# Adding the bias of a ternary feed-forward layer on GpSimd instead of by a product on TensorE

**Profile.** How to read it: one execution, slowest core, us unless ns; L and a number is a source line. 1 busy time by engine, 2 the same in 40 slices (tenths; PEclk the granted TensorE clock), 3 DMA queues, 4 the chain that set the end, 5 groups by cost and what they waited for, 6 DMA issues and landing times.

```text
span 921.1 us, 16652 instructions; the slowest of 8 cores (914.3 to 921.1 us)
## 1 busy us (share of the span) xinstructions
PE 844.4 (92%) x4772; PEld 367.0 (40%) x4772; DVE 443.9 (48%) x914; ACT 666.8 (72%) x926; POOL 20.6 (2%) x42
## 2 busy tenths in 40 slices
PE   3899999878998999999999999999989999999787
PEld 1356455323443344334543433333333333333333
DVE  2333443656455444633555343654543454444586
ACT  1233333757887688888888889889978889888575
POOL 4000000000000000000000000000000000000000
PEclk9999999989999999999999999999999999999998
DMA  9988764734573356633348738513442404511112
GB/s 136 156 179 233 159 149 158 152 106 136 157 173 101 87 132 135 215 104 108 117 110 209 159 101 259 187 56 112 143 127 86 166 1 166 166 47 47 46 70 91
DMA packets 49721, 120.71 MB, mean 131 GB/s; under 512 B 3939, under 2 KB 34787, under 8 KB 45028
## 3 DMA queue, kind: packets, MB, share of 16 engines
q1 hardware_dynamic: 44164, 98.58, 34.0%
q0 software_dynamic: 5472, 21.07, 14.7%
HBM read 107.16 MB, written 33.55 MB: 153 GB/s over the span
## 4 chain that ended last, share of the span: by engine, by line
PE 72%; issue 8%; DVE 7%; DMA 7%; ACT 5%; POOL 1%; DVEq 0%; ACTq 0%; SPq 0%; POOLq 0%
PE pAS L453 23%; PE pSC L430 14%; PE pFl L390 11%; PE pFl L386 7%; PE pFl L398 5%; ACT exp_b L561 5%; DMA w_v<-wvT 5%; PE pFl L411 4%; PE pFl L402 3%; DVE avs L719 2%; PE pSC L411 1%; DMA q_run<-q_scr 1%; PE pSC L402 1%; DVE attn_n L728 1%; DMA v_scr<-v_stg 1%
## 5 line engine op out<-in xcount | busy, mean ns | idle before, releaser
L561 ACT ACTIVATE exp_b<-pSC 128x1024 bf16<-128x1024 f32 (+2 forms) x576 | 516.4, 950 | 107.3 <-PE pSC L430 102.8
L453 PE MATMUL pAS<-exp_b,v_run 128*128 128x512 bf16 (+7 forms) x1280 | 280.7, 346 | 29.0 <-DVE avs L719 12.7
L430 PE MATMUL pSC<-q_run,k_run 64*128 64x512 bf16 (+7 forms) x1280 | 185.1, 345 | 15.8 <-ACT exp_b L561 9.1
L453 PEld LDWEIGHTS pAS<-exp_b,v_run 128*128 128x128 bf16 x1280 | 96.9, 98 | 160.0 <-issue 96.5
L386 PE MATMUL pFl<-x_T,w_k 128*128 128x512 bf16 x512 | 126.4, 389 | 13.2 <-DMA x_T<-x_kvT 10.8
L430 PEld LDWEIGHTS pSC<-q_run,k_run 64*128 64x128 bf16 x1280 | 58.1, 93 | 166.8 <-issue 158.6
L390 PE MATMUL pFl<-w_v,x_T 128*128 128x512 bf16 x512 | 122.7, 381 | 1.2 <-DMA w_v<-wvT 1.2
L386 PEld LDWEIGHTS pFl<-x_T,w_k 128*128 128x128 bf16 x512 | 50.3, 100 | 72.3 <-issue 20.8
L635 DVE TENSOR_TENSOR rcos<-kraw,cs_b 128x1024 bf16<-128x1024 bf16 (+1 forms) x64 | 35.7, 558 | 81.3 <-ACT kraw L483 48.7
L390 PEld LDWEIGHTS pFl<-w_v,x_T 128*128 128x128 bf16 x512 | 49.9, 98 | 58.5 <-issue 3.0
L483 ACT CAST kraw<-pFl 128x512 bf16<-128x512 f32 x48 | 28.0, 586 | 57.1 <-PE pFl L386 35.0
(11 more groups left out here) (79 smaller groups left out, 439.5 us busy)
## 6 DMA issues: line engine op xcount, KB each, us to landing
v_scr<-v_stg SPq DMA_DIRECT2D x8, 1536.0 KB, 7.5
v_run<-v_scr SPq DMA_DIRECT2D x8, 1536.0 KB, 9.7
v_run<-v_scr SPq DMA_DIRECT2D x8, 1152.0 KB, 9.3
x_T<-x_kvT POOLq DMA_DIRECT2D x8, 1024.0 KB, 10.7
k_scr<-krot SPq DMA_DIRECT2D x32, 256.0 KB, 4.9
y<-x_own SPq DMA_DIRECT2D x16, 512.0 KB, 5.6
k_run<-k_scr SPq DMA_DIRECT2D x8, 1024.0 KB, 6.8
out<-y SPq DMA_DIRECT2D x16, 512.0 KB, 2.9
```

Source lines behind the costliest of these rows:

```text
L430: mm = te.matmul(pSC[u % 2][:, e * 512 + off:e * 512 + off + nc_], k_run[bi][r, t * 128:(t + 1) * 128], q_run[bi][r, c0:512], start=True, ...
L453: mm = te.matmul(pAS[hh][:, c0:512], v_run[bi][:, w0:w0 + 128], exp_b[u % 4][:, hh * 512 + off:hh * 512 + off + nc_], **place)
L561: sc.activation(exp_b[u % 4][:].rearrange("p (e c) -> p e c", e=2)[:, :, 0:w], pSC[u % 2][:].rearrange("p (e c) -> p e c", e=2)[:, :, 0:w] ...
```

**Starting point.**

- times of three runs: 923.57, 981.15, 970.53 us (median 970.53)
- the profiled execution's own time: 922.74 us
- its span (slowest of 8 cores; all 914.3 to 921.1): 921.1 us
- PE busy: 844.4 us (92%)
- ACT busy: 666.8 us (72%)
- DVE busy: 443.9 us (48%)
- POOL busy: 20.6 us (2%)
- granted TensorE clock, mean: 0.985

**Computes.**

```python
x = layernorm(x + attention(x, W_qkv, W_o))          # 16 heads of 64, causal, rotary embedding, S = 4096, D = 1024
scale = max(act_scale, 1e-5)
x_int = clip(round(x / scale), -127, 127)
f = einsum('bsi,oi->bso', x_int * scale, ternary_weight - 1) + bias
x = layernorm(x + f)                                 # x: (4, 4096, 1024) float32
```

**Modification.** The ninth product of F, its two constant tiles and their set-up are gone. The bias is loaded into all 128 partitions (0.5 MB) once the projections are stored, and GpSimd adds it to y of each tile, 128 x 1024 float32, as soon as VectorE has read y for the quantising (s_uf). VectorE waits for that add (s_yb) before it takes the first F piece of the tile.

```diff
-NITEM = {"K": 8, "V": 8, "Q": 8, "O": 8, "T": 2, "F": 9}
+NITEM = {"K": 8, "V": 8, "Q": 8, "O": 8, "T": 2, "F": 8}
...
-        onesb = sb("onesb", [128, 128], BF16)
-        biasb = sb("biasb", [128, D], BF16)
...
-        bias_row = avs[0:1, :]
...
+        bias_all = sb("bias_all", [128, D], F32)
...
+            g.wait_ge(s_brow, 16)
+            for i in range(NT):
+                g.wait_ge(s_uf, i + 1)
+                g.tensor_tensor(y[i % NY][:], y[i % NY][:], bias_all[:], ALU.add).then_inc(s_yb, 1)
...
-            sy.dma_start(out=bias_row, in_=bias_in).then_inc(s_brow, 16)
...
                         if p == 159:
                             for g in range(NY):
                                 xo_load(g)
+                            sy.dma_start(out=bias_all[:], in_=bias_in.to_broadcast([128, D])).then_inc(s_brow, 16)
...
-                elif k < 8:
+                else:
                     mm = te.matmul(bank, xqT[i % 2][:, k * 128:(k + 1) * 128],
                                    w_fT[:, k * 1024 + q * 512:k * 1024 + (q + 1) * 512],
-                                   start=(k == 0), stop=False, skip_group_check=True)
-                else:
-                    mm = te.matmul(bank, onesb[:, :], biasb[:, q * 512:(q + 1) * 512],
-                                   start=False, stop=True, skip_group_check=True)
+                                   start=(k == 0), stop=(k == 7), skip_group_check=True)
...
-            te.wait_ge(s_cons, 8)
...
-            v.memset(onesb[:], 0.0).then_inc(s_cons, 1)
-            v.memset(biasb[:], 0.0).then_inc(s_cons, 1)
...
-            v.tensor_scalar(biasb[0:1, :], bias_row, sc_sb[0:1, 2:3], None, op0=ALU.mult).then_inc(s_cons, 1)
...
                 else:
+                    if q == 0:
+                        v.wait_ge(s_yb, i + 1)
                     v.scalar_tensor_tensor(half(y[i % NY], q), bank, sprime_bc[:, 0:1], half(y[i % NY], q),
                                            op0=ALU.mult, op1=ALU.add).then_inc(s_evD, 1)
```

More of the change, by code:

```diff
@@ L187, in build_nc @@
         s_bn, s_mv, s_l, s_rstd = sems("s_bn", 2), sems("s_mv", 2), sems("s_l", 2), sems("s_rstd", 2)
-        s_nb, s_yln, s_uf, s_up, s_xq, s_yo = sem("s_nb"), sem("s_yln"), sem("s_uf"), sem("s_up"), sem("s_xq"), sem("s_yo")
+        s_nb, s_yln, s_uf, s_up, s_xq, s_yo, s_yb = sem("s_nb"), sem("s_yln"), sem("s_uf"), sem("s_up"), sem("s_xq"), sem("s_yo"), sem("s_yb")
         s_out = sems("s_out", NY)
@@ L600, in dve_prog @@
             v.reciprocal(sc_sb[0:1, 2:3], sc_sb[0:1, 1:2]).then_inc(s_cons, 1)
-            v.memset(onesb[:], 0.0).then_inc(s_cons, 1)
-            v.memset(biasb[:], 0.0).then_inc(s_cons, 1)
             v.memset(epsb[:], EPS)
             v.memset(rndb[:], -RND).then_inc(s_cons, 1)
-            v.wait_ge(s_cons, 6)
-            v.memset(onesb[0:1, :], 1.0).then_inc(s_cons, 1)
-            v.wait_ge(s_brow, 16)
-            v.tensor_scalar(biasb[0:1, :], bias_row, sc_sb[0:1, 2:3], None, op0=ALU.mult).then_inc(s_cons, 1)
             v.wait_ge(s_bcmm, 2)
```

**After the run.** The edit hardly moved the run time (+0.29%).

The changed kernel takes 927.86 us against 925.13 us before (medians of 20 runs each). Over the undisturbed runs the ratio is 1.0029, 95% interval 1.0017 to 1.0041: slower by 0.3%, about 2.7 us.

What follows compares the result with a forecast made beforehand. TensorE was taken to pace the stretch with the bias products. From 922.7 us, minus 3.5 (products in the steps), minus 2.5 (products in the tail), plus 2.5 (clamps delayed by adds) gave 919.2 us; predicted 919, range 913 to 925.

Steps and rivals of the forecast that it cites:

- A tile waits several microseconds between its quantising and its F pieces, so the adds are hidden: Attention steps: GpSimd's adds finish within each tile's wait before its F pieces, so they were counted as costing nothing.
- The clash itself: Tail, tiles 12 to 15: an add starting first delays VectorE's clamp of uf; 30% of 8.4 us counted, 2.5 us.
- 2.1 us for an add: Estimated GpSimd time per 128x1024 float32 add, the middle of 1.4 to 2.8 us, from VectorE's rate.
- The products removed from the tail: Tail behind the attention steps: 12 bias products removed, most on the chain at about 0.22 us each; 2.5 us saved.
- 20 products in the steps: Attention steps: 20 bias products removed at 0.21 us each, given as 4.3 us, counted as 3.5 us saved.
- ScalarE's 232.77 of 268 us: ScalarE's busy time from 594 to 862 us; its slack was called small but existing, so 3.5 us was counted.
- The 0.5 MB load of the broadcast bias is off the path: Loading the bias into all partitions was claimed to lie off the chain and given no cost.
- The way to a slower time: Tail: if all four clamps wait for a whole add, 8.4 us replaces 2.5 us, giving 925.1 us.

**Why the prediction was wrong.**

The forecast was 919 us (913 to 925), some 3.5 us faster; measured were 927.86 us, slower by 2.7 us (ratio 1.0029, 1.0017 to 1.0041). Of the 8.7 us between the two, 2.4 us are the starting point (922.7 us, one profiled execution, against the median of 925.13 us); 6.2 us are the change. **The main cause is GpSimd's add in the attention steps.** It runs 2.86 us a tile, and until it ends VectorE's next pass is held up, if it is a fast one (its only tensor operand in SBUF, the on-chip memory of the tiles, 1024 elements a partition in some 0.7 us) or has two operands in SBUF: the conversion to xq, 0.69 us before, took 2.6 us in all twelve tiles of the steps. For three tiles (0, 6, 11) the last masks of an iteration stand behind it, TensorE idles 3.3 us instead of 1.4, and on most cores its granted clock then falls to half for some microseconds. (An iteration here is the 11 or 15 attention steps of one pair of heads; the ten from 22 to 31 span the twelve adds of the steps.) With the adds alone taken out the kernel took 920.99 us, ratio to before 0.9945; with the adds (and the load of the bias) put into the kernel before, its ninth product kept, it took 934.81 us, ratio 1.0108; with the same adds in the changed kernel begun at steps without masks, 922.39 us, ratio 0.9952.

- *"A tile waits several microseconds between its quantising and its F pieces, so the adds are hidden" in the steps.* This is the step that failed. It asked only whether the add would be done in time for its consumer, and it was: the trace has no wait for the add's result. The cost came to VectorE's other work, which does not use that result. The sum put it at nothing; adds and no adds differ by 7.6 us over the ten iterations, nearly all in three of them (2.7 + 2.7 + 2.8).
- *The clash itself, counted in the tail: the clamp waits for the add, 2.5 us.* The mechanism was named, the place and the victim were wrong. Add and clamp start on the same signal, but the clamp was 0.04 to 0.05 us ahead each time and kept its 0.69 us; the add took longer (2.86 against 2.35 us alone). What it then blocks is VectorE's next fast pass. In the tail that is not xq, which ScalarE makes there, but evictions and statistics with one operand from SBUF, which run beside an add at 0.68 and 0.69 us. Only one uf pass was stretched, by 0.66 us. With and without the adds the tail took nearly the same time (35.82 and 35.95 us), where 2.5 us had been counted. In the steps, where xq is VectorE's, the clash was not counted at all.
- *2.1 us for an add.* It takes 2.35 us alone. A small miss; it changes nothing.
- *The products removed from the tail, 2.5 us.* Near: from the end of the steps to the end of the kernel the time fell by 2.9 us, from 53.0 to 50.1 us, without the adds.
- *20 products in the steps, 3.5 us.* (20 x 0.21 is 4.2, not 4.3.) Mis-sized: over the ten iterations the kernel without the adds took 331.6 us against 332.1, 0.5 us less, and that is a sum of shifts. Iterations 28 and 30 didn't gain at all (34.16 to 34.17, 34.22 to 34.22 us). TensorE reaches the scores earlier and then waits for ScalarE's exponentials to empty their buffer: from 550 to 872 us on core 1 these waits grew from 4.8 us (12 times) to 8.5 us (22 times), 3.7 us that eat most of the 4.2. The chain over iteration 28, share by line, kernel before:

```profile
by line: PE pAS L453 37.1%; PE pSC L430 23.6%; PE pFl L402 12.1%; PE pFl L411 10.2%; issue 6.1%; DVE avs L719 3.8%; ACT exp_b L561 2.2%; DVE y L665 2.0%; PE pFl L408 1.3%; PE pFl L415 1.3%; DVE mst L680 1.2%; DVE exp_b L745 0.2%; DVEq L737 
```

  and with products and adds both gone:

```profile
by line: ACT exp_b L556 22.6%; issue 21.1%; PE pAS L449 20.0%; PE pSC L426 12.6%; PE pFl L410 8.3%; PE pFl L401 3.8%; DVE avs L708 3.8%; DVE y L654 2.0%; ACT recb L503 1.5%; ACT recb L497 1.3%; PE pFl L407 1.3%; ACTq L555 0.7%; DVE exp_b L7
```

  The exponentials go from 2% to 23% of the chain. ScalarE's 232.77 of 268 us looked like slack of 13%, but it isn't spread evenly: in steps in which ScalarE also makes a logarithm (recb), that and two exponentials take 0.41 + 1.94 us, and such steps lie 2.28 to 2.41 us apart in both kernels. Besides, fewer F items moved the schedule: the normalising of tile 5 left the step just ahead of a copy of avs (iteration 26, 36.36 to 34.22 us), while iterations 23, 25 and 27 got 1.1, 0.4 and 0.5 us longer.
- *"The 0.5 MB load of the broadcast bias is off the path."* Not settled. The load falls into iteration 23, and with the adds taken out four of 8 cores then waited 0.9 to 2.4 us for a load of attention values, where one core waited 0.5 us before. No run leaves out the load alone, so its part in iteration 23's 1.1 us is open.
- *The way to a slower time, all four clamps of the tail blocked, 925.1 us.* The direction came true, but not by that way: no clamp was blocked.

Sum: products in the steps -0.5, products in the tail -2.9, adds +7.4 (the steps' +7.6 and the tail's -0.2), together +4.0 us from iteration 22 to the end in the profiled executions. The start of the kernel, which the change leaves alone but for set-up, was 1.7 us shorter in that execution (526.4 against 528.2 us), and 1 to 1.8 us longer in those of the experiments; it differs from execution to execution, so I don't count it. The median of the runs says +2.7.

The Trainium skill, "SBUF — State Buffer", section "Who interferes with whom", says that GpSimd shares a port pair with VectorE, that VectorE takes it in its 2-port modes or with two SBUF inputs, and that whoever issues first makes the other block fully. The traces agree with that rule: xq 0.69 to 2.64 us, a two-operand mask 0.3 to 2.45 us, evictions and statistics with one SBUF input unchanged at 0.68 and 0.69 us, the add 2.35 to 2.86 us behind the clamp. The prediction named the part on the fast modes and then applied it to one place only.

**What to carry to other kernels.**

- Before work goes to an idle GpSimd, list what VectorE does in the 2 to 3 us after each start: passes at the fast rate or with two operands in SBUF waited for its end here, and whatever stands behind them in VectorE's program waited too. That the result isn't needed for long doesn't help.
- If the add must be there, choose its start: behind the pass it would block, and away from work that TensorE waits for. The same 16 adds cost about 7 us in one place and 1 to 2 us in another.
- Where two engines take turns in a loop, matmuls taken from the one that looks busiest may only uncover the other: ask what the shorter step would then wait for, not how busy the other is on average.

**What the runs showed of the hardware that was not expected.**

A GpSimd add of 128x1024 float32 takes 2.35 us alone, with little spread (2.34 to 2.37 us when it begins behind xq, on all 8 cores). Two engines released by one semaphore did not start in random order: for all 16 adds on all 8 cores VectorE was 0.04 to 0.05 us ahead of GpSimd, so in this kernel it was the following pass that paid, and not the one begun with the add. And a stall can have a second price: 1.9 us more of idleness made an iteration 2.1 us longer on cores whose granted clock stayed at 1.00, and 2.4 to 3.6 us longer on cores where it was 0.50 for a while. Whether it fell differed from core to core with the same 3.3 us of idleness.
